# Full attention: fold and normalise with channels on partitions, row sums joined on GpSimd

## The chip, the cores and the metric

The kernel runs on one core of a Trainium2 chip. The metric is device time in microseconds (us) of one launch. Engines: PE is TensorE (PEld its weight loads), DVE is VectorE, ACT is ScalarE, POOL is GpSimd, SP is SyncE.

## The reference

Four stages work one after the other on a stream of 2 images, 64 channels, 48x48 pixels: a local attention, a full attention of three layers, a channel attention with a feed-forward part, and a state-space block. The stage that matters here is the second:

```python
def _unit(x, w1, b1, a1, w2, b2, a2, w3, b3, a3, wc, bc):
    e1 = prelu(conv1x1(x, w1, b1), a1)
    e2 = prelu(conv1x1(x, w2, b2), a2)
    asm = prelu(conv1x1(x, w3, b3), a3)
    q = e1.reshape(N, C, H * W).transpose(0, 2, 1)
    k = e2.reshape(N, C, H * W)
    score = jax.nn.softmax(jnp.matmul(q, k), axis=2)
    v = asm.reshape(N, C, H * W).transpose(0, 2, 1)
    att = jnp.matmul(score, v).transpose(0, 2, 1).reshape(N, C, H, W)
    return jax.nn.gelu(conv3x3(att, wc, bc), approximate=False)
res = x
for _ in range(3):
    res = _unit(res, ...)
return x + res
```

Here C is 64 and H * W is 2304, so the score matrix of one image and layer is 2304 x 2304.

## The kernel before, in words

`full_attention` works in six passes (3 layers x 2 images). A pass has six groups, one for each chunk of 384 query pixels (`CH`), and a group has nine steps (`STEPS_G`) of 256 keys each: 36 groups, 324 steps. Keys lie on partitions in a step, queries on the free dimension. Numbers are split into a high and a low half (`hi` and `lo`, fp32r) so that products keep near-float32 precision.

A step n goes through the engines like this. TensorE's `scores` writes the scores of 256 keys by 384 queries to two PSUM banks (lines 786 and 787, four matmuls); there are two such pairs of banks, so the scores of step n wait for `lo` of step n-2. ScalarE takes the exponential in place (917) and copies the high half to `hi` (927). VectorE subtracts to get `lo` (`low`, 1051). TensorE's `weigh` multiplies values by `hi` and `lo` (803 and 804, four matmuls) into two banks that collect over the group. GpSimd adds up `hi` over the steps in `hsum` (1147): a row sum per query, in two halves of 384.

Beside the steps run the key maxima of the group that comes 13 steps later: TensorE multiplies a block of 128 queries by up to 512 keys (`key_scores`, 760) and VectorE reduces it (`key_max`, 1036), 15 such pieces a group; `max_row` (767) turns the maxima. Projections of the next pass and the 3x3 convolution of the previous pass are `side` jobs, at fixed step numbers of a pass: `PROJ_AT` and `CONV_AT` (lines 55 and 58). The GELU of the previous pass stands at step 8 (`GELU_AT`), the taking over of x by GpSimd at steps 10 to 15 (`X_AT`).

At the end of a group g, in the iterations after its last step (`ended(i, after)` gives the group that ended `after` iterations ago):

- after 0: ScalarE's `sums` copies the two collected banks to `osum` (933).
- after 1: TensorE's `fold_up` works in three tiles of 128 queries. For each tile it multiplies a slice of `osum` as stationary operand by `fold` and by a part of the identity (816 and 817, 65 columns) and the two halves of `hsum` by ones (819, 1 column). Queries come out on partitions, with channels and the sum of weights on the free dimension. It waits for `osum` and for the last `acc` of GpSimd.
- after 2: VectorE's `normalise` takes the reciprocal of the three sums per partition (1058, 128x3) and multiplies (1062, 128x192) to `att_q`. TensorE's `turn_back` transposes `att_q` in three tiles (827), so that channels are on partitions again. ScalarE's `back_high` (940) copies the high half from PSUM to the padded image `att`.
- after 3: VectorE's `back_low` (1069) subtracts for the low half, with PSUM as an operand.

Pieces, projections, convolutions, folds, transposes and maximum rows share two PSUM banks (`BANK_M`) in turn. The order is worked out beforehand in `take`: each use has a slot, and waits (`free`) for the semaphore that tells that the previous holder of that bank is done. A fold's bank is released by `att_q`, that of a transpose by `att_lo`. Each engine works its instructions off in the order in which the code issues them, iteration by iteration (`ITERS`); on VectorE an iteration holds the side job of the iteration before, `normalise`, `back_low`, the key maxima and `low`.

Of the kernel before, what the change touches and what calls it, by code (L numbers as in the profile page):

```python
# [13 lines left out]
ALU = mybir.AluOpType  # L14
# [5 lines left out]
P = 128  # L20
# [3 lines left out]
CH = RC * W  # L24
# [27 lines left out]
NHI = 5  # L52
NLO = 3
VW = P + 2
CONV_AT = (-4, -1, 0, 3, 5, 6)
GELU_AT = 8
X_AT = 10
PROJ_AT = (13, 16, 17, 19, 21, 22, 24, 26, 29, 31, 33, 35, 38, 39, 41)
BANK_S, BANK_M, BANK_O = (0, 2), (4, 5), 6

HD = 8
# [568 lines left out]
def full_attention(nc, T, sem):  # L630

    with ExitStack() as ctx:
        def sb(name, shape, dt=F32):
            return ctx.enter_context(nc.sbuf_tensor(name, shape, dt))
# [12 lines left out]
        osum = sb("osum", [P, 2, CH])  # L647
        kmx = sb("kmx", [P, 2, TRIPLE, PIECES])
        nmax = sb("nmax", [P, 2, TRIPLE])
        inv = sb("inv", [P, 2, TRIPLE])  # L650
        att_q = sb("att_q", [P, TRIPLE, C])
        att = [sb(f"attn{b}", [P, A1, A1], F32R) for b in range(B)]
        neg = sb("neg1", [P, 2, CH])
        full = sb("full", [P, 2, CH])
        tmp = sb("tmp1", [C, 2, CH])
        fold = sb("fold", [P, C + 1])
        ones = sb("ones1", [P, 1])
        oms = sb("oms", [P, 3])
        ones_r = sb("ones_r", [P, CH], F32R)
        bias_r = sb("bias_r", [P, 3, P], F32R)  # L660
# [4 lines left out]
        S = {}  # L665
        for n in ("zero", "bias", "ones", "k_ones", "whi", "wsplit", "cwhi", "consts", "conv_w", "xhi", "x1", "ycopy",
                  "kmm", "kred", "nmax", "mrow", "mcp", "qcopy", "st", "pos", "hi", "lo", "pv", "acc", "osum",
                  "fold", "inv", "att_q", "xt", "att_hi", "att_lo",
                  "jmm", "jneg", "jfull", "jhi", "jlo", "cmm", "ctmp", "ycp", "gelu", "ydup", "xlo", "res"):
            S[n] = sem("l1_" + n)  # L670

# [49 lines left out]
        for i in ITERS:  # L721
            for j in JOBS.get(i, []):
                take_side(j)
            if ended(i, 2) is not None:
                take(("xt", ended(i, 2)), "att_lo", ended(i, 2) + 1)
            if row_of(i):
                take(("row", row_of(i)), "mcp", row_of(i) + 1)
            if ended(i, 1) is not None:
                take(("fold", ended(i, 1)), "att_q", ended(i, 1) + 1)
            take_pieces(pieces(i, 0))  # L730
            take_pieces(pieces(i, 1))

# [9 lines left out]
        with nc.Block() as block:  # L742
            @block.tensor
            def _(pe):
# [63 lines left out]
                def fold_up(g, t):  # L808
                    key = ("fold", g)
                    if t == 0:  # L810
                        free(pe, key)
                        pe.wait_ge(S["osum"], g + 1)
                        pe.wait_ge(S["acc"], (g + 1) * (STEPS_G - 1))
                    at = slice(t * P, (t + 1) * P)
                    o = PS[:, bank(key), t * (C + 1):(t + 1) * (C + 1)]
                    pe.matmul(o, osum[:, 0, at], fold[:], start=True, stop=False)
                    pe.matmul(o, osum[:, 1, at], ident[:, 0:C + 1], start=False, stop=False)
                    for h in range(2):
                        mm = pe.matmul(o[:, C:C + 1], hsum[:, g % 2, h, at], ones[:], start=False, stop=(h == 1))
                    mm.then_inc(S["fold"], 1)  # L820

                def turn_back(g):
                    key = ("xt", g)
                    free(pe, key)
                    pe.wait_ge(S["att_q"], g + 1)
                    for t in range(TRIPLE):
                        mm = pe.transpose(PS[0:C, bank(key), t * P:(t + 1) * P], att_q[:, t, :], ident[:])
                    mm.then_inc(S["xt"], 1)

                def side(j, part):  # L830
                    kind, p, c = j
# [43 lines left out]
                for i in ITERS:  # L875
                    for j in JOBS.get(i, []):
                        side(j, 0)
                    for j in JOBS.get(i, []):
                        side(j, 1)
                    for j in JOBS.get(i, []):  # L880
                        side(j, 2)
                    if ended(i, 2) is not None:
                        turn_back(ended(i, 2))
                    scores(i + 1)
                    if row_of(i):
                        max_row(row_of(i))
                    if ended(i, 1) is not None:
                        fold_up(ended(i, 1), 0)
                    if ended(i, 1) is not None:
                        fold_up(ended(i, 1), 1)  # L890
                    if ended(i, 1) is not None:
                        fold_up(ended(i, 1), 2)
                    for g, j in pieces(i, 0):
                        key_scores(g, j)
                    weigh(i - 1)
                    for g, j in pieces(i, 1):
                        key_scores(g, j)

            @block.scalar
            def _(act):  # L900
# [33 lines left out]

                def back_high(g):
                    p, c = divmod(g, NCH)
                    act.wait_ge(S["xt"], g + 1)
                    if p >= 2 and c == 0:
                        act.wait_ge(S["cmm"], NCH * (p - 1))
                    act.copy(att[p % B][0:C, 1 + RC * c:1 + RC * (c + 1), 1:1 + W],  # L940
                             PS[0:C, bank(("xt", g)), 0:CH].rearrange("p (h w) -> p h w", w=W)
                             ).then_inc(S["att_hi"], 1)

                def side(j):
# [40 lines left out]
                for i in ITERS:  # L985
                    expo(i)
                    if row_of(i - 1):
                        query_copy(row_of(i - 1))
                        max_copy(row_of(i - 1))
                    high(i)  # L990
                    for j in JOBS.get(i, []):
                        side(j)
                    if ended(i, 0) is not None:
                        sums(ended(i, 0))
                    if ended(i, 2) is not None:
                        back_high(ended(i, 2))
                    p, at = divmod(i, STEPS_G * NCH)
                    if at == GELU_AT and 1 <= p < PASSES:
                        gelu(p - 1)
# [3 lines left out]
            def _(dve):  # L1003
# [17 lines left out]
                dve.tensor_scalar(oms[:], T["slopes"][:], -1.0, 1.0, ALU.mult, ALU.add)  # L1021
                dve.memset(fold[:], 0.0).then_inc(S["zero"], 1)
                dve.wait_ge(S["zero"], 2)
                dve.tensor_tensor(fold[:, 0:C], ident[:, 0:C], ident[:, C:P], ALU.add).then_inc(S["consts"], 1)
                dve.memset(ones[:], 1.0).then_inc(S["consts"], 1)
                for b in range(B):
                    v = vt[b][:, 0:KT * VW].rearrange("p (k w) -> p k w", w=VW)
                    dve.memset(v[:, :, P:VW].bitcast(F32), 1.0)
# [25 lines left out]
                def normalise(g):  # L1054
                    r = g % 2
                    dve.wait_ge(S["fold"], TRIPLE * (g + 1))
                    o = PS[:, bank(("fold", g)), 0:TRIPLE * (C + 1)].rearrange("p (k c) -> p k c", c=C + 1)
                    dve.reciprocal(inv[:, r, :], o[:, :, C]).then_inc(S["inv"], 1)
                    dve.wait_ge(S["inv"], g + 1)
                    if g >= 1:  # L1060
                        dve.wait_ge(S["xt"], g)
                    dve.tensor_tensor(att_q[:], o[:, :, 0:C], inv[:, r, :].unsqueeze(2).broadcast_to([P, TRIPLE, C]),
                                      ALU.mult).then_inc(S["att_q"], 1)

                def back_low(g):
                    p, c = divmod(g, NCH)
                    dve.wait_ge(S["att_hi"], g + 1)
                    at = slice(1 + RC * c, 1 + RC * (c + 1))
                    dve.tensor_tensor(att[p % B][C:P, at, 1:1 + W],
                                      PS[0:C, bank(("xt", g)), 0:CH].rearrange("p (h w) -> p h w", w=W),  # L1070
                                      att[p % B][0:C, at, 1:1 + W].bitcast(F32), ALU.subtract).then_inc(S["att_lo"], 1)

                def side(j):
# [24 lines left out]
                for i in ITERS:  # L1098
                    for j in JOBS.get(i - 1, []):
                        side(j)  # L1100
                    if ended(i, 2) is not None:
                        normalise(ended(i, 2))
                    if ended(i, 3) is not None:
                        back_low(ended(i, 3))
                    for g, j in pieces(i - 1, 0):
                        key_max(g, j)
                    for g, j in pieces(i - 1, 1):
                        key_max(g, j)
                    low(i)
# [16 lines left out]
            def _(pool):  # L1126
# [7 lines left out]
                def add(n):  # L1134
# [9 lines left out]
                    else:  # L1144
                        pool.wait_ge(S["acc"], (STEPS_G - 1) * g + k - 1)
                    before = hi[:, (n - 1) % NHI].bitcast(F32) if k == 1 else hsum[:, g % 2]
                    pool.tensor_tensor(hsum[:, g % 2], before, hi[:, n % NHI].bitcast(F32), ALU.add  # L1147
                                       ).then_inc(S["acc"], 1)

                def side(j):  # L1150
                    kind, p, c = j
# [46 lines left out]
                    side(j)  # L1198
                for i in ITERS:
                    add(i - 1)  # L1200
                    p, at = divmod(i, STEPS_G * NCH)
                    for c in range(NCH):
                        if at == X_AT + c and p + 1 < PASSES:
# [793 lines left out]
```

## Time and profile before

| what | value |
|---|---|
| median of 3 runs | 1843.4 us (1830.09 to 1849.68) |
| profiled execution | 1838.67 us |
| its span, first to last instruction | 1836.9 us |
| mean granted TensorE clock | 0.859 of full speed |
| full attention within the span | some 211 to 1218 us |

Times within the trace are counted from the span's start. A granted clock of 1.00 is 2.4 GHz, one of 0.5 is 1.2 GHz. Matmuls are pipelined: the duration of one is longer than the distance to the next. In the timeline a row with "x2" or more holds several instructions in one, with the time from the first start to the last end. What stands in brackets is the idle time of the engine ahead of the row, and what ended it.

### The profile page before, as it was taken

The page shows a single profiled execution, that of the slowest core. Times are in us where ns is not written, and L with a number is a line of the kernel's source. Part 1 is how long each engine was busy: PE and PEld are TensorE (multiplying, and loading weights), DVE is VectorE, ACT ScalarE, POOL GpSimd, SP SyncE. Part 2 cuts the span into 40 slices and gives each one's busy share as a digit, 9 for nine tenths or more (in the row PEclk, how much of TensorE's full clock was granted, in tenths as well). Part 3 has the DMA queues.
Part 4 walks back from the last instruction along what each step waited for, and adds up shares of the span by engine and source line. Part 5 has one row for each costly group of instructions (what it writes and reads, how often), then busy time and mean ns, then how long its engine had stood idle before and what let it go on. Part 6 is the DMA issues. An engine that isn't in the chain of part 4 may idle for free. (4 is left out here: it accounts for less than half of the span.)

```text
span 1836.9 us, 22042 instructions
## 1 busy us (share of the span) xinstructions
PE 1591.8 (87%) x7170; PEld 1243.9 (68%) x7170; DVE 1277.0 (70%) x1921; ACT 1031.7 (56%) x1590; POOL 1000.7 (54%) x769
## 2 busy tenths in 40 slices
PE   6999889998999899999989999967798648777776
PEld 4888567898889789888978988845343225444442
DVE  4555566776777687588768758633566468999995
ACT  2222356766676677677667667731453655555554
POOL 3000438865875787498578756710495005555552
PEclk8555668998999899899989989988798558998998
DMA  3000000000000000000000000000000000000000
GB/s 69 15 0 0 1 1 1 1 1 14 1 1 1 13 1 1 13 1 1 1 14 1 1 14 1 1 13 0 1 1 0 1 0 1 1 1 1 1 1 26
DMA packets 7877, 9.83 MB, mean 5 GB/s; under 512 B 6224, under 2 KB 6496, under 8 KB 7264
## 3 DMA queue, kind: packets, MB, share of 16 engines
q1 hardware_dynamic: 7376, 6.64, 1.7%
q10 hardware_dynamic: 400, 1.93, 0.4%
q8 instruction: 53, 0.87, 0.2%
q14 instruction: 48, 0.39, 0.1%
HBM read 2.33 MB, written 1.18 MB: 2 GB/s over the span
## 5 line engine op out<-in xcount | busy, mean ns | idle before, releaser
L1147 POOL TENSOR_TENSOR hsum<-hsum,hi 128x768 f32<-128x768 f32 x252 | 463.0, 1837 | 116.8 <-ACT hi L927 85.2
L1051 DVE TENSOR_TENSOR lo<-PS,hi 128x768 fp32r<-128x768 f32 x324 | 308.5, 952 | 128.2 <-ACT hi L927 126.5
L1036 DVE TENSOR_REDUCE kmx<-PS 128x1 f32<-128x512 f32 (+1 forms) x540 | 332.1, 632 | 39.7 <-PE PS L760 36.0
L917 ACT ACTIVATE PS<-PS 128x768 f32<-128x768 f32 x324 | 259.2, 800 | 77.1 <-PE PS L787 77.0
L927 ACT CAST hi<-PS 128x768 fp32r<-128x768 f32 x324 | 259.7, 801 | 10.0
L786 PE MATMUL PS<-q_hl,k_hh 128*128 128x384 f32 x648 | 239.2, 369 | 26.4 <-DVE lo L1051 25.1
L1891 POOL TENSOR_TENSOR hc<-h,cs 128x768 f32<-128x768 f32 x96 | 175.3, 1826 | 132.3 <-DVE h L1852 126.8
L787 PE MATMUL PS<-q_hm,k_l 65*128 65x384 f32 x648 | 228.0, 352 | 0.0
L803 PE MATMUL PS<-hi,vw 128*128 128x384 f32 x648 | 225.7, 348 | 0.0
L760 PE MATMUL PS<-k_hh,q_hl 128*128 128x512 f32 (+1 forms) x540 | 221.3, 414 | 4.7 <-DVE full L1090 2.4
L804 PE MATMUL PS<-lo,vw 128*128 128x384 f32 x648 | 225.1, 347 | 0.0
L1852 DVE TENSOR_TENSOR_SCAN h<-PS,last,dbx 128x768 f32<-128x768 f32 x96 | 174.3, 1816 | 7.4 <-ACT PS L1817 6.4
L1785 PE MATMUL PS<-hc,ident 128*128 128x384 f32 x384 | 151.7, 521 | 12.5 <-DVE yt L1857 10.8
L786 PEld LDWEIGHTS PS<-q_hl,k_hh 128*128 128x128 f32 x648 | 129.4, 200 | 48.2 <-DVE lo L1051 38.4
L1817 ACT ACTIVATE PS<-dt,amat 128x768 f32<-128x768 f32 x96 | 87.2, 908 | 92.8 <-DVE h L1852 92.7
L1767 PE MATMUL PS<-bc,hot_r 128*128 128x384 f32 x192 | 64.6, 421 | 80.2 <-DVE dbx L1841 60.5
L804 PEld LDWEIGHTS PS<-lo,vw 128*128 128x128 f32 x648 | 127.1, 196 | 9.2
L787 PEld LDWEIGHTS PS<-q_hm,k_l 65*128 65x128 f32 x648 | 129.6, 200 | 3.6
L803 PEld LDWEIGHTS PS<-hi,vw 128*128 128x128 f32 x648 | 127.9, 197 | 0.2 <-DVE lo L1051 0.2
L760 PEld LDWEIGHTS PS<-k_hh,q_hl 128*128 128x128 f32 x540 | 108.1, 200 | 27.4 <-DVE full L1090 11.6
L1147 POOL TENSOR_TENSOR hsum<-hi 128x768 f32<-128x768 f32 x36 | 65.4, 1818 | 109.6 <-ACT hi L927 89.7
L1785 PEld LDWEIGHTS PS<-hc,ident 128*128 128x128 f32 x384 | 77.6, 206 | 45.3 <-issue 19.7
(320 smaller groups left out, 2893.5 us busy)
## 6 DMA issues: line engine op xcount, KB each, us to landing
y<-y SPq DMA_DIRECT2D x6, 576.0 KB, 4.4
stream<-in_x ACTq DMA_DIRECT2D x1, 1152.0 KB
out<-res SPq DMA_DIRECT2D x3, 384.0 KB, 2.3
q<-qk_h SPq DMA_DIRECT2D x8, 45.6 KB
k<-qk_h ACTq DMA_DIRECT2D x8, 45.6 KB
q<-qk_l SPq DMA_DIRECT2D x8, 45.6 KB
k<-qk_l ACTq DMA_DIRECT2D x8, 45.6 KB
nat_conv<-in_L_conv_wc SPq DMA_DIRECT2D x2, 144.0 KB
```

The lines of the kernel that those rows point to most:

```text
L760: pe.matmul(PS[:, bank(("key", g, j)), 0:at.stop - at.start], q_hl[b][:, q], k_hh[b][:, at], start=True, stop=True).then_inc(S["kmm"], 1)
L786: pe.matmul(o, k_hh[b][:, t], q_hl[b][:, chunk(c)], start=True, stop=False)
L787: mm = pe.matmul(o, k_l1[b][:, t], q_hm[:, g % 2, :], start=False, stop=True)
L803: pe.matmul(PS[:, BANK_O, 0:CH], vt[b][:, at:at + P], hi[:, n % NHI, h, :], start=first, stop=last)
L804: mm = pe.matmul(PS[:, BANK_O + 1, 0:CH], vt[b][:, at + C:at + C + P], lo[:, n % NLO, h, :], start=first, stop=last)
L917: act.activation(ps, ps, ACT.Exp).then_inc(S["pos"], 1)
L927: act.copy(hi[:, n % NHI, :, :], PS[:, BANK_S[n % 2]:BANK_S[n % 2] + 2, 0:CH]).then_inc(S["hi"], 1)
L1036: dve.tensor_reduce(kmx[:, g % 2, t, w:w + 1], PS[:, bank(("key", g, j)), 0:min(512, N - 512 * w)], AX.X, ALU.max).then_inc(S["kred"], 1)
L1051: dve.tensor_tensor(lo[:, n % NLO, :, :], PS[:, BANK_S[n % 2]:BANK_S[n % 2] + 2, 0:CH], hi[:, n % NHI, :, :].bitcast(F32), ALU.subtract).t ...
L1147: pool.tensor_tensor(hsum[:, g % 2], before, hi[:, n % NHI].bitcast(F32), ALU.add).then_inc(S["acc"], 1)
L1785: mm = pe.matmul(PS[:, BANK_Y + j, 0:CH], ident[:], hc[:, s % NB, j * CH:(j + 1) * CH], start=(s == 0), stop=(s == DS - 1))
L1891: pool.tensor_tensor(hc[:, s % NB, :], h[:, s % NB, :], cs[:, s % NB, :], ALU.mult).then_inc(s_hc, 1)
```

## The change

The fold is turned round: `fold` (now three 128x128 matrices) is the stationary operand and the collected sums are the moving one, 384 columns at a time, so that channels stay on partitions 0 to 63 and the sum of weights stands on each of the partitions 64 to 127. Three matmuls make a group's fold: two on `osum`, one on `hsum`. GpSimd first adds the two halves of `hsum` (`join`), and the third matmul waits for it. VectorE takes the reciprocal of 64x384 sums and multiplies 64x384 values to `att_f` in SBUF, two buffers in turn. The transposes are gone. `back_high` and `back_low` read `att_f` and each stand one iteration later (after 3 and after 4). The fold's bank is released by `att_f`; there is no slot for a transpose. On TensorE the fold stands ahead of `max_row`. One convolution moves from step 0 to 1, one projection from step 24 to 23.

```diff
-CONV_AT = (-4, -1, 0, 3, 5, 6)
+CONV_AT = (-4, -1, 1, 3, 5, 6)
-PROJ_AT = (13, 16, 17, 19, 21, 22, 24, 26, 29, 31, 33, 35, 38, 39, 41)
+PROJ_AT = (13, 16, 17, 19, 21, 22, 23, 26, 29, 31, 33, 35, 38, 39, 41)
...
-        inv = sb("inv", [P, 2, TRIPLE])
-        att_q = sb("att_q", [P, TRIPLE, C])
+        inv = sb("inv", [C, 2, CH])
+        att_f = sb("att_f", [C, 2, CH])
...
-        fold = sb("fold", [P, C + 1])
-        ones = sb("ones1", [P, 1])
+        fold = sb("fold", [P, TRIPLE, P])
...
-            if ended(i, 2) is not None:
-                take(("xt", ended(i, 2)), "att_lo", ended(i, 2) + 1)
+            if ended(i, 1) is not None:
+                take(("fold", ended(i, 1)), "att_f", ended(i, 1) + 1)
             if row_of(i):
                 take(("row", row_of(i)), "mcp", row_of(i) + 1)
-            if ended(i, 1) is not None:
-                take(("fold", ended(i, 1)), "att_q", ended(i, 1) + 1)
...
                     if t == 0:
                         free(pe, key)
                         pe.wait_ge(S["osum"], g + 1)
-                        pe.wait_ge(S["acc"], (g + 1) * (STEPS_G - 1))
-                    at = slice(t * P, (t + 1) * P)
-                    o = PS[:, bank(key), t * (C + 1):(t + 1) * (C + 1)]
-                    pe.matmul(o, osum[:, 0, at], fold[:], start=True, stop=False)
-                    pe.matmul(o, osum[:, 1, at], ident[:, 0:C + 1], start=False, stop=False)
-                    for h in range(2):
-                        mm = pe.matmul(o[:, C:C + 1], hsum[:, g % 2, h, at], ones[:], start=False, stop=(h == 1))
-                    mm.then_inc(S["fold"], 1)
-
-                def turn_back(g):
-                    key = ("xt", g)
-                    free(pe, key)
-                    pe.wait_ge(S["att_q"], g + 1)
-                    for t in range(TRIPLE):
-                        mm = pe.transpose(PS[0:C, bank(key), t * P:(t + 1) * P], att_q[:, t, :], ident[:])
-                    mm.then_inc(S["xt"], 1)
+                    if t == 2:
+                        pe.wait_ge(S["join"], g + 1)
+                    pe.matmul(PS[:, bank(key), 0:CH], fold[:, t, :], osum[:, t, :] if t < 2 else hsum[:, g % 2, 0, :],
+                              start=(t == 0), stop=(t == 2)).then_inc(S["fold"], 1)
...
-                    if ended(i, 2) is not None:
-                        turn_back(ended(i, 2))
                     scores(i + 1)
+                    if ended(i, 1) is not None:
+                        fold_up(ended(i, 1), 0)
                     if row_of(i):
                         max_row(row_of(i))
-                    if ended(i, 1) is not None:
-                        fold_up(ended(i, 1), 0)
...
                 def back_high(g):
-                    act.wait_ge(S["xt"], g + 1)
+                    act.wait_ge(S["att_f"], g + 1)
...
-                             PS[0:C, bank(("xt", g)), 0:CH].rearrange("p (h w) -> p h w", w=W)
+                             att_f[:, g % 2, :].rearrange("p (h w) -> p h w", w=W)
                              ).then_inc(S["att_hi"], 1)
...
+                    if ended(i, 3) is not None:
+                        back_high(ended(i, 3))
                     if ended(i, 0) is not None:
                         sums(ended(i, 0))
-                    if ended(i, 2) is not None:
-                        back_high(ended(i, 2))
...
-                dve.tensor_tensor(fold[:, 0:C], ident[:, 0:C], ident[:, C:P], ALU.add).then_inc(S["consts"], 1)
-                dve.memset(ones[:], 1.0).then_inc(S["consts"], 1)
+                dve.tensor_tensor(fold[:, 0, 0:C], ident[:, 0:C], ident[:, C:P], ALU.add).then_inc(S["consts"], 1)
+                dve.tensor_copy(fold[:, 1, 0:C], ident[:, 0:C]).then_inc(S["consts"], 1)
+                dve.memset(fold[C:C + 1, 1, C:P], 1.0)
+                dve.memset(fold[:, 2, C:P], 1.0)
...
                 def normalise(g):
                     r = g % 2
                     dve.wait_ge(S["fold"], TRIPLE * (g + 1))
-                    o = PS[:, bank(("fold", g)), 0:TRIPLE * (C + 1)].rearrange("p (k c) -> p k c", c=C + 1)
-                    dve.reciprocal(inv[:, r, :], o[:, :, C]).then_inc(S["inv"], 1)
+                    dve.reciprocal(inv[:, r, :], PS[C:P, bank(("fold", g)), 0:CH]).then_inc(S["inv"], 1)
                     dve.wait_ge(S["inv"], g + 1)
-                    if g >= 1:
-                        dve.wait_ge(S["xt"], g)
-                    dve.tensor_tensor(att_q[:], o[:, :, 0:C], inv[:, r, :].unsqueeze(2).broadcast_to([P, TRIPLE, C]),
-                                      ALU.mult).then_inc(S["att_q"], 1)
+                    if g >= 2:
+                        dve.wait_ge(S["att_hi"], g - 1)
+                    dve.tensor_tensor(att_f[:, r, :], PS[0:C, bank(("fold", g)), 0:CH], inv[:, r, :], ALU.mult
+                                      ).then_inc(S["att_f"], 1)
...
                     if ended(i, 2) is not None:
                         normalise(ended(i, 2))
-                    if ended(i, 3) is not None:
-                        back_low(ended(i, 3))
                     for g, j in pieces(i - 1, 0):
                         key_max(g, j)
+                    if ended(i, 4) is not None:
+                        back_low(ended(i, 4))
...
+                def join(g):
+                    pool.wait_ge(S["acc"], (STEPS_G - 1) * (g + 1))
+                    pool.tensor_tensor(hsum[:, g % 2, 0, :], hsum[:, g % 2, 0, :], hsum[:, g % 2, 1, :], ALU.add
+                                       ).then_inc(S["join"], 1)
...
                     add(i - 1)
+                    if ended(i, 0) is not None:
+                        join(ended(i, 0))
```

## Rows read from the trace of the kernel before

**Rows 1.** The page, busy time and share of the span by engine.
```profile
PE 1591.8 (87%) x7170; PEld 1243.9 (68%) x7170; DVE 1277.0 (70%) x1921; ACT 1031.7 (56%) x1590; POOL 1000.7 (54%) x769
```

**Rows 2.** Busy time in full attention: PE, PEld, DVE, ACT, POOL, clock, DMA, GB/s.
```profile
211.00:1218.00 1007.00, 947.29 (x5088) 835.04 (x5088) 719.93 (x1141) 684.17 (x950) 701.45 (x514) 0.92 0.02 4
```

**Rows 3.** Timeline of TensorE at a plain boundary: start, us, line, operation.
```profile
873.43 0.44 PE L786 MATMUL PS<-q_hl,k_hh 128*128 128x384 f32 x1
...
874.28 0.41 PE L816 MATMUL PS<-fold,osum 128*128 128x65 f32 x2
...
876.95 0.36 PE L760 MATMUL PS<-k_hh,q_hl 128*128 128x256 f32 x1
877.15 0.34 PE L803 MATMUL PS<-hi,vw 128*128 128x384 f32 x1
...
877.86 0.49 PE L827 MATMUL PS<-ident,att_q 128*64 128x128 f32 x3
878.10 0.42 PE L786 MATMUL PS<-q_hl,k_hh 128*128 128x384 f32 x1
...
880.04 0.34 PE L786 MATMUL PS<-q_hl,k_hh 128*128 128x384 f32 x1
...
881.91 0.38 PE L786 MATMUL PS<-q_hl,k_hh 128*128 128x384 f32 x1
```

**Rows 4.** Timeline of VectorE at the same boundary.
```profile
875.75 0.96 DVE L1051 TENSOR_TENSOR lo<-PS,hi 128x768 fp32r<-128x768 f32 x1 [1.18 <-ACT hi L927]
877.13 0.18 DVE L1058 RECIPROCAL inv<-PS 128x3 f32<-128x3 f32 x1 [0.42 <-PE PS L819]
877.34 0.36 DVE L1062 TENSOR_TENSOR att_q<-PS,inv 128x192 f32<-128x192 f32 x1
...
877.95 0.95 DVE L1051 TENSOR_TENSOR lo<-PS,hi 128x768 fp32r<-128x768 f32 x1
878.93 0.55 DVE L1069 TENSOR_TENSOR attn<-PS,attn 64x384 fp32r<-64x384 f32 x1
...
880.84 0.95 DVE L1051 TENSOR_TENSOR lo<-PS,hi 128x768 fp32r<-128x768 f32 x1
```

**Rows 5.** Timeline of TensorE in the state-space stage, float32 matmuls of 384 columns.
```profile
1559.80 0.49 PE L1785 MATMUL PS<-hc,ident 128*128 128x384 f32 x1
...
1560.82 1.45 PE L1785 MATMUL PS<-hc,ident 128*128 128x384 f32 x4
```

**Rows 6.** Groups of VectorE by line and shape, after full attention: busy, mean ns.
```profile
L1263 DVE RECIPROCAL ln_inv<-ln_sd 128x72 f32<-128x72 f32 x1 | 0.6, 603 | 0.5 <-ACT ln_sd L1279 0.5
```

**Rows 7.** Timeline of TensorE and VectorE at a boundary at iteration 29.
```profile
827.88 0.35 PE L863 MATMUL PS<-ones_r,bias_r 128*128 128x384 f32 x1
...
828.67 0.42 PE L786 MATMUL PS<-q_hl,k_hh 128*128 128x384 f32 x1
...
827.16 0.18 DVE L1058 RECIPROCAL inv<-PS 128x3 f32<-128x3 f32 x1 [0.42 <-PE PS L819]
...
831.88 0.95 DVE L1051 TENSOR_TENSOR lo<-PS,hi 128x768 fp32r<-128x768 f32 x1
```

**Rows 8.** Timeline of TensorE at a boundary at iteration 11, fold to next matmul.
```profile
770.24 0.52 PE L816 MATMUL PS<-fold,osum 128*128 128x65 f32 x2
...
775.22 0.56 PE L760 MATMUL PS<-k_hh,q_hl 128*128 128x256 f32 x1
```

**Rows 9.** Groups of GpSimd in the feed-forward part, an addition of 128x384.
```profile
L1445 POOL TENSOR_TENSOR part<-part,prod 128x384 f32<-128x384 f32 x24 | 23.9, 995 | 3.4
```

**Rows 10.** Waits of TensorE in full attention: us in total, times, longest.
```profile
PE PS L816 <- POOL hsum L1147: 4.6, 3, 2.9
```

**Rows 11.** Busy time around folds, columns as in rows 2.
```profile
385.20:388.60 3.40, 3.40 (x30) 3.25 (x29) 1.78 (x4) 3.13 (x5) 1.67 (x1) 1.00 0.00 0
388.60:392.00 3.40, 3.40 (x14) 3.08 (x13) 2.08 (x5) 1.00 (x2) 1.96 (x2) 0.50 0.00 0
...
1163.40:1166.80 3.40, 3.40 (x13) 3.04 (x12) 2.24 (x5) 1.27 (x2) 1.82 (x2) 0.50 0.00 0
```

More of the change, by code:

```diff
@@ L667, in full_attention @@
                   "kmm", "kred", "nmax", "mrow", "mcp", "qcopy", "st", "pos", "hi", "lo", "pv", "acc", "osum",
-                  "fold", "inv", "att_q", "xt", "att_hi", "att_lo",
+                  "join", "fold", "inv", "att_f", "att_hi", "att_lo",
                   "jmm", "jneg", "jfull", "jhi", "jlo", "cmm", "ctmp", "ycp", "gelu", "ydup", "xlo", "res"):
@@ L1069, in back_low @@
                     dve.tensor_tensor(att[p % B][C:P, at, 1:1 + W],
-                                      PS[0:C, bank(("xt", g)), 0:CH].rearrange("p (h w) -> p h w", w=W),
+                                      att_f[:, g % 2, :].rearrange("p (h w) -> p h w", w=W),
                                       att[p % B][0:C, at, 1:1 + W].bitcast(F32), ALU.subtract).then_inc(S["att_lo"], 1)
```

## The prediction

> **What bounds the kernel now.** I read the stages first, then one group boundary on two engines, then the prices. The busy shares of the page [rows 1] put TensorE first (87%), but that is an average over five stages. The stretch of full attention [rows 2] is 1007.0 of the 1836.9 us span: TensorE 947.3 us busy at a mean granted clock of 0.92, VectorE 719.9, GpSimd 701.5. Everything that the change touches lies there, so the question is what the engines do around a group's end (36 groups: 3 layers x 2 images x 6 chunks).
>
> The timeline shows one such boundary without a projection near, local iterations 46 to 48 of a pass [rows 3, 4]. TensorE has no gap: scores at 873.43, the fold from 874.28 until the next matmul at 876.95, weighing from 877.15, transposes at 877.86, scores at 878.10, 880.04 and 881.91. VectorE ends a lo at 876.71 (875.75+0.96), waits 0.42 for the fold, needs 0.18 for the reciprocal and 0.36 for the multiplication, and then has no idle: its next lo are at 877.95 and 880.84. This matters because a scores block waits for the lo two steps back. The lo of 877.95 ends at 878.90, the scores that need it start at 880.04: TensorE is the later one, with 1.1 us to spare. The lo of 880.84 ends at 881.79, the scores that need it start at 881.91: here VectorE is the bound. So TensorE bounds the boundary and VectorE follows within 0.1 to 1.1 us. Whatever VectorE is given beyond that is paid by TensorE.
>
> **What TensorE is spared.** Fold before: 876.95-874.28 = 2.67 us. Transposes: 878.10-877.86 = 0.24. After: three float32 matmuls of 384 columns, each two instructions; four of that shape take 1.45 us, of which the last takes 0.49 [rows 5], so (1.45-0.49)/3 = 0.32 from one to the next, 6 x 0.32 = 1.93. Spared: 2.67+0.24-1.93 = 1.0 us a boundary, 36 us in all, if TensorE could use it.
>
> **What VectorE is given.** The reciprocal goes from 128x3 to 64x384. No row shows that shape. Three elements take 0.18 [rows 4], 72 take 0.603 [rows 6]: (603-180)/69 = 6.1 ns an element, so 180+381x6.1 = 2.5 us. Bounds: below, an ordinary VectorE operation over 64x384 with a PSUM operand, 0.55 at 878.93 [rows 4]; above, the 603 ns scaled whole, x384/72 = 3.2. I take 2.5, as two rows of the same operation give the slope. The multiplication is 64x384 from PSUM now, 0.55 instead of 0.36. Together 3.1 instead of 0.58 (877.13 to 877.71 with its gap).
>
> **The boundary again, with these prices.** TensorE: fold 874.28 to 876.2, the 256-key block, weighing (0.7) to 877.0, scores to 877.7. Its next instruction is a key block that takes the PSUM bank of the fold; before, that bank was released by the multiplication at 877.7, so nothing waited. VectorE: lo ends at 876.71, reciprocal 876.75 to 879.3, multiplication to 879.9. So TensorE stands from 877.7 to 879.9, with weighing and another key block (0.23+0.7+0.23) queued behind the waiting key block. VectorE: key maximum, then the lo that was at 877.95, now 880.2 to 881.15; the scores that need it start at about 881.3 instead of 880.04 (+1.25). Two key maxima (1.2) and the next lo, 882.35 to 883.3; its scores start at 883.4 instead of 881.91: **+1.5**. The subtraction for the low half (878.93, 0.55) moves one iteration later, which is why it is not +2.0 here. From there the order repeats the old one, 1.5 us later, since neither engine has idle to give.
>
> Boundaries with projections: at local iterations 29 and 38 a projection is issued right behind the fold and takes its bank. Before, it ran at 827.88 and the scores at 828.67 [rows 7]. After: the lo before ends at 826.74 (as in the plain case, 0.42 before the old reciprocal at 827.16), reciprocal and multiplication end at 829.9, the projection needs 0.55, scores at 830.55: +1.9. The lo of 831.88 comes at about 833.0 (+1.2, the low half being gone from ahead of it). I take +1.5 again. At iteration 20 three projections follow in TensorE's queue (21, 22 and, by the edit of the list, 23 instead of 24), which leave VectorE room; from nothing to +1.4, I take +0.7. At iteration 11 TensorE runs at half clock behind the GELU: the old fold needs 775.22-770.24 = 4.98 us [rows 8], the new one 2 x 1.93 = 3.9, and VectorE's 3.1 us lies beside slow scores and weighing: -0.9. GpSimd is filling x then and ends later than TensorE would, so that I count it as 0 (bounds -0.9 and +1.5).
>
> **Pool's join, and what I cost at nothing.** The join is one 128x384 addition, 1.0 us [rows 9], 36 of them. GpSimd is 70% busy in this stage, and the fold waited for hsum only 3 times, 4.6 us in all [rows 10]. Only the third matmul of the fold waits for it, 1.3 us after the first, so the join is hidden behind two matmuls and GpSimd's idle; without that cover it is 1.0 a boundary. Behind it in GpSimd's queue stand the next group's additions and the projections' low halves. The copy to the high half moves one iteration later on ScalarE and reads SBUF: off the path, as ScalarE is 68% busy in the stage and already waited there for the transposes. The low half on VectorE stays at 0.55 (bounds 0.4 and 0.6). Larger constants at the stage's start: under 0.6 us, once. Moving a convolution from iteration 0 to 1 changes the order of the same work: 0, between -1 and +1 a pass. No DMA is added or moved past.
>
> **Sum.** Boundaries: 6 at iteration 11 (0), 5 at 20 (+0.7 = 3.5), 10 at 29 and 38 (+1.5 = 15), and 15 others, among them those of the last layer without projections (+1.5 = 22.5): **+41 us**. The profiled execution took 1838.67 us around its span of 1836.9; 1838.7+41 = **1880**. It lies 0.3% under the median of the runs, 1843.4.
>
> **The clock** is the part that I can't size well. After nine boundaries (first 388.6, last 1163.4) the granted clock falls from 1.00 to 0.5 for about 3.4 us right after the fold, with 14 matmuls where 30 ran before [rows 11]; there TensorE had no gap, only the thin matmuls of the fold (65 columns and 1). Each costs at most 1.7 us of work, up to 15 in all. The new fold is dense, which could spare these, but it is followed by a standstill of 2.2 us, which could bring as many or more. I take them as equal.
>
> **Rivals.**
> 1. *The reciprocal is as cheap as an ordinary operation* (0.55). Then the multiplication ends at 877.9, at TensorE's 877.7: nothing stands and the 36 us are gained, 1803, **faster**. It decides from where reciprocal and multiplication end within 1.5 us of the fold's end. For it: the lower bound. Against: 72 elements already take 0.603 [rows 6]. Chance 0.08.
> 2. *The delay is caught up.* Where TensorE is the bound behind the boundary, half of the 41 vanishes, and the nine falls of the clock go with the thin fold: 1838.7+20-15 = 1844. For it: the 1.1 us to spare [rows 3, 4]. Against: TensorE itself is late, and has no gap to make it up. Chance 0.14.
> 3. *The clock falls behind nearly every boundary:* 27 more x about 1.4 = +38, 1918. For it: a standstill of 2.2 us is no busier than the old fold was. Against: behind the boundary VectorE bounds, so a slow TensorE is partly free. Chance 0.15.
> 4. *The join is late:* GpSimd fills x at iterations 10 to 15 and has projections to iteration 42; if the third matmul waits 1 us at ten boundaries, 1890. Against: 3 waits in 36 before. Chance 0.08.
> The forecast itself has 0.55, with a range of its own of 1862 to 1900.
>
> **How the numbers follow.** A measurement of this kernel tells about 1% (18 us) from no change. Faster: rival 1, 0.08. Within 1%: rival 2, 0.14. Slower: the rest, 0.78. The range leaves out rival 1 and the tails of the others: 1842 to 1920.
>
> **What would show it.** Right: the reciprocal of 64x384 at about 2.5 us; TensorE idle at each plain boundary for some 2 us with the key block released by the multiplication; reciprocals one group further apart by 1.5 us; the fold at 1.9 us. Wrong: a reciprocal under 1 us, no gap behind the fold, or a fold that starts its third matmul late on GpSimd.

## The result and the profile after

The changed kernel takes 1885.0 us (median of 4 runs, 1878.8 to 1890.1), the kernel before beside it 1844.2; the quotient of these medians is 1.022, and the ratio that counts only runs in the faster of the chip's two states is 1.026, 95% interval 1.0226 to 1.0300. The profiled execution took 1886.3 us, 47.6 more than that of before; the forecast was +41 and 1880.

The page's first part, to be held against [rows 1]: TensorE 20 us less busy, VectorE 92 us more, and the span 47.7 us longer.

```profile
PE 1571.7 (83%) x6414; PEld 1183.4 (63%) x6414; DVE 1368.7 (73%) x1923; ACT 1031.7 (55%) x1590; POOL 1041.8 (55%) x805
```

VectorE's groups by line and shape in full attention (busy us, mean ns of one, idle before them). The reciprocal takes 2559 ns, the multiplication 549, the low half 616.

```profile
L1042 DVE RECIPROCAL inv<-PS 64x384 f32<-64x384 f32 x36 | 92.1, 2559 | 26.5 <-PE PS L812 25.9
...
L1053 DVE TENSOR_TENSOR attn<-att_f,attn 64x384 fp32r<-64x384 f32 x36 | 22.2, 616 | 1.2
L1046 DVE TENSOR_TENSOR att_f<-PS,inv 64x384 f32<-64x384 f32 x36 | 19.8, 549 | 1.2
```

A plain boundary of the last layer, where no projection is near: the timeline of TensorE (compare [rows 3]) ...

```profile
1160.69 1.53 PE L812 MATMUL PS<-osum,fold 128*128 128x384 f32 x4
1162.06 0.81 PE L812 MATMUL PS<-hsum,fold 128*128 128x384 f32 x2
1162.41 0.58 PE L757 MATMUL PS<-k_hh,q_hl 128*128 128x256 f32 x1
...
1163.53 0.34 PE L783 MATMUL PS<-q_hl,k_hh 128*128 128x384 f32 x1
...
1166.30 0.50 PE L757 MATMUL PS<-k_hh,q_hl 128*128 128x512 f32 x1 [1.90 <-DVE att_f L1046]
...
1167.97 0.52 PE L783 MATMUL PS<-q_hl,k_hh 128*128 128x384 f32 x1
```

... and of VectorE (compare [rows 4]).

```profile
1162.11 0.96 DVE L1036 TENSOR_TENSOR lo<-PS,hi 128x768 fp32r<-128x768 f32 x1 [1.18 <-ACT hi L910]
1163.10 2.56 DVE L1042 RECIPROCAL inv<-PS 64x384 f32<-64x384 f32 x1
1165.69 0.55 DVE L1046 TENSOR_TENSOR att_f<-PS,inv 64x384 f32<-64x384 f32 x1
...
1166.50 0.94 DVE L1036 TENSOR_TENSOR lo<-PS,hi 128x768 fp32r<-128x768 f32 x1
...
1168.82 0.95 DVE L1036 TENSOR_TENSOR lo<-PS,hi 128x768 fp32r<-128x768 f32 x1
```

Read them together. The fold is 1.72 us long (1160.69 to 1162.41) and waits for nothing. The reciprocal starts right behind the lo, holds VectorE and the fold's PSUM bank until 1166.24 with the multiplication, and TensorE stands for 1.90 us before the key block that takes this bank. The next lo comes 4.39 us after the one before it, where [rows 4] have 2.20. Then, at 1167.97, a 384-column matmul takes 0.52 instead of 0.34: the clock has fallen.

TensorE's waits in the stage (us in total, times, longest) show this standstill at 34 of 36 boundaries, and the wait for the joined sums ([rows 10]) once:

```profile
PE PS L757 <- DVE att_f L1046: 41.7, 24, 1.9
PE PS L783 <- DVE lo L1036: 27.1, 14, 4.3
PE PS L835 <- DVE att_f L1046: 13.1, 5, 2.6
PE PS L848 <- DVE att_f L1046: 13.1, 5, 2.6
...
PE PS L812 <- POOL hsum L1136: 0.9, 1, 0.9
```

The two rows of 13.1 us are projections that are queued right behind the fold, at iterations 29 and 38. One of these, at iteration 38 of the second pass:

```profile
535.08 0.34 PE L801 MATMUL PS<-lo,vw 128*128 128x384 f32 x1
538.03 0.44 PE L835 MATMUL PS<-bias_r,ones_r 128*128 128x384 f32 x1 [2.62 <-DVE att_f L1046]
...
539.01 0.40 PE L840 MATMUL PS<-w3lo,x_hl 128*128 128x64 f32 x1
...
540.08 0.67 PE L783 MATMUL PS<-q_hl,k_hh 128*128 128x384 f32 x1
...
546.38 0.67 PE L783 MATMUL PS<-q_hl,k_hh 128*128 128x384 f32 x1
```

After 2.62 us of standstill come twelve matmuls of 64 columns, and from 539.0 the clock is at half speed. The windows (columns as in [rows 2]) show how long, and beside it the stretch behind the plain boundary above:

```profile
539.00:552.70 13.70, 13.70 (x50) 13.31 (x49) 6.98 (x12) 5.79 (x9) 6.53 (x6) 0.50 0.01 1
1167.00:1170.40 3.40, 3.40 (x12) 3.20 (x12) 3.08 (x5) 0.88 (x2) 0.97 (x1) 0.51 0.00 0
```

The same standstill of 2.6 us and the same twelve matmuls stand at iteration 38 of five passes, and the half clock there lasts 13.7, 13.7, 3.4, 6.8 and 3.4 us, so that they alone don't set its length. The distances to the next reciprocal are 33.0 us in the first two passes and 28.3 to 29.8 in the others, against 25.4 before. At iteration 29, where a projection's matmuls have 384 columns, the half clock lasts 3.4 or 6.8 us.

Where the time went, by place. Each figure is the sum, over the six passes, of the distance from the reciprocal of that boundary to the next one, after minus before (the starts of the 36 reciprocals, 281.6 to 1206.5 before and 278.2 to 1253.4 after). The middle column is what the prediction gives for the same place.

| boundary at iteration | predicted, us | measured, us |
|---|---|---|
| 11 | 0 | -8.9 |
| 20 | +5.0 | +6.1 |
| 29 | +9.0 | +18.3 |
| 38 | +9.0 | +26.1 |
| 47 | +9.0 | +5.7 |
| 2 of the next pass (none behind the last) | +9.0 | +2.9 |
| ahead of the first and behind the last | 0 | -2.7 |
| sum (before rounding) | +41 | +47.6 |

In the last pass alone, which has no projections, the two distances behind iterations 20 and 29 go from 20.94 and 20.92 to 23.47 and 23.47, +2.5 each. In this stage the records show half clock in 28 stretches, 147 us, instead of 16, 102 us.

### The profile page after: what moved, and what is told of

It reads as the page before. It is cut to its first block and busy times, and to the rows that moved or that the text cites. A ratio compares the mean times of both kernels' runs of the same rounds, so it can differ in the third digit from the quotient of the medians.

```text
span 1884.6 us, 20531 instructions
## 1 busy us (share of the span) xinstructions
PE 1571.7 (83%) x6414; PEld 1183.4 (63%) x6414; DVE 1368.7 (73%) x1923; ACT 1031.7 (55%) x1590; POOL 1041.8 (55%) x805
## 3 DMA queue, kind: packets, MB, share of 16 engines
q10 hardware_dynamic: 400, 1.93, 0.4%
## 5 line engine op out<-in xcount | busy, mean ns | idle before, releaser
L757 PE MATMUL PS<-k_hh,q_hl 128*128 128x512 f32 (+1 forms) x540 | 237.5, 443 | 45.1 <-DVE att_f L1046 41.7
L1042 DVE RECIPROCAL inv<-PS 64x384 f32<-64x384 f32 x36 | 92.1, 2559 | 26.5 <-PE PS L812 25.9
L939 ACT ACTIVATE neg<-PS 128x384 f32<-128x384 f32 x90 | 44.3, 492 | 111.6 <-PE PS L852 62.8
```

Of the source, the lines that this page charges most:

```text
L757: pe.matmul(PS[:, bank(("key", g, j)), 0:at.stop - at.start], q_hl[b][:, q], k_hh[b][:, at], start=True, stop=True).then_inc(S["kmm"], 1)
```

## The experiments

Ratios are against the kernel before on the same chip, with 95% intervals.

**e1: the division made cheap.**

```
-   dve.reciprocal(inv[:, r, :], PS[C:P, bank(("fold", g)), 0:CH])
+   dve.tensor_scalar(inv[:, r, :], PS[C:P, bank(("fold", g)), 0:CH], 0.0, 1.0e-3, ALU.mult, ALU.add)
```

> The changed kernel with the reciprocal replaced by an ordinary VectorE operation of the same shape that writes a constant, so the division by the row sums is left out. Theory (the long reciprocal is the price, the dense fold a gain): TensorE's 1.0 us a boundary becomes usable and the standstill goes, 1800 to 1815 us against 1844 before. Rival (the price lies in the moved steps, the join or the fold itself): it stays within 15 us of the changed kernel's 1885.

1802.4 against 1835.3 us: 0.982 (0.9781 to 0.9859). One instruction of 559 ns in place of 2559 takes 83 us from the changed kernel and makes it faster than the one before:

```profile
L1042 DVE TENSOR_SCALAR inv<-PS 64x384 f32<-64x384 f32 x36 | 20.1, 559 | 38.6 <-PE PS L812 38.2
```

The half-clock stretches are 5, all behind the GELU. So the new fold costs nothing by itself; all of the loss hangs on the reciprocal's length, and the falls of the clock are its consequence. In the last pass, without projections, a boundary takes 20.95 us, as it did before (20.9): the 1.0 us spared on TensorE is spent there on a wait for VectorE's lo.

```profile
1138.06 0.44 PE L783 MATMUL PS<-q_hl,k_hh 128*128 128x384 f32 x1 [0.99 <-DVE lo L1036]
```

The gain of 33 us on the kernel before lies in the passes with projections. It has the size of the half clock that is gone (102 us before, 34 here, at most 34 us of TensorE's work); that it is this alone isn't shown.

**e2: the standstill filled,** to keep the clock up.

```
-   for h in range(2):
+   for h in (0, 1) * (3 if k == 3 and n > STEPS_G else 1):
```

> The changed kernel with the scores of each group's fourth step issued three times over (same operands, same result, two of them for nothing), 1.4 us of TensorE work put into the standstill. Theory (about 1 us at some 20 boundaries is the half clock that follows the standstill): the low stretches go and the time falls to 1860 to 1870 us although TensorE does more. Rival (VectorE alone sets the boundary): 1885 or a few us above, with the granted clock better but of no use.

1889.6 us, 1.029 (1.0253 to 1.0328): a miss. The stretches at half clock halve (28 to 14, 147 to 85 us) and the time stays. In the last pass there is none left, and a boundary still takes 22.95 against 23.47 after and 20.93 before: of the 2.5 us there, 2.0 are VectorE's and 0.5 the clock's. The added matmuls lie within the standstill there, as TensorE still waits 0.5 us for `att_f` behind them. At iterations 29 and 38 the distances stay long (27 to 33 us); what the added matmuls themselves cost there isn't told apart.

**e3: both job lists as before.**

```
-CONV_AT = (-4, -1, 1, 3, 5, 6)
+CONV_AT = (-4, -1, 0, 3, 5, 6)
...
-PROJ_AT = (13, 16, 17, 19, 21, 22, 23, 26, 29, 31, 33, 35, 38, 39, 41)
+PROJ_AT = (13, 16, 17, 19, 21, 22, 24, 26, 29, 31, 33, 35, 38, 39, 41)
```

> The changed kernel with both job lists as before (convolution at step 0, projection at step 24). Theory (the lists are not the price): within 8 us of 1885. Rival (the moved jobs cost): 1865 or less.

1890.9 us, 1.0298 (1.026 to 1.0335). The change's two moves in the lists aren't the price.

**e4: the kernel before with an extra reciprocal** of 64x384 in VectorE's queue after the bank is released.

```
+   junk = sb("junk1", [C, CH])
...
+   dve.reciprocal(junk[:], ones_r[0:C, :].bitcast(F32))
```

> The kernel before with one more reciprocal of 64x384 on VectorE behind the multiplication that releases the fold's bank; its result isn't used. Theory (VectorE's own time counts, as it follows TensorE by 0.1 to 1.1 us): 36 x (2.55 less about 1 us to spare) = +45 to +65, 1890 to 1910. Rival (only holding the PSUM bank costs, VectorE's time is hidden): within 10 us of 1844.

1899.9 us, 1.0352 (1.0307 to 1.0397), +64.6. TensorE's wait for the fold's bank is not needed for the loss: 91.2 us put into VectorE's queue cost 0.7 us each, with the old fold and its bank already released. TensorE now stands for a bank that a key maximum holds, which is queued behind the reciprocal; so e4 shows that VectorE's time counts, and not that no bank is waited for.

```profile
1182.62 0.50 PE L761 MATMUL PS<-k_hh,q_hl 128*128 128x512 f32 x1 [1.45 <-DVE kmx L1037]
```

**e5: the inverse on ScalarE,** exp(-ln x).

```
+   act.activation(inv[:, r, :], PS[C:P, bank(("fold", g)), 0:CH], ACT.Ln)
...
+   act.activation(inv[:, r, :], inv[:, r, :], ACT.Exp, scale=-1.0)
...
-   dve.reciprocal(inv[:, r, :], PS[C:P, bank(("fold", g)), 0:CH])
```

> The changed kernel with the inverse of the sums made on ScalarE as exp(-ln(sum)), two operations of 64x384 behind the high half; VectorE's multiplication stands behind its lo, and TensorE weighs ahead of the key block that takes the fold's bank. Theory (VectorE's long reciprocal is the price): 1805 to 1825 us, faster than the kernel before. Rival (any late release of the fold's bank costs the same): 1850 or more. If ScalarE loads a table at each of the two functions, about 2.6 us a boundary more and above 1850 for that reason; the table loads in the profile tell that apart.

1939.0 us, 1.0564 (1.0528 to 1.06): a miss that tells nothing on VectorE, for ScalarE's groups show two table loads at every boundary, 92 us in all:

```profile
L926 ACT ACT_TABLE_LOAD x36 | 46.2, 1283 | 0.6
L928 ACT ACT_TABLE_LOAD x36 | 46.2, 1283 | 0.6
```

**e6: no projection right behind a fold** in the changed kernel.

```
-PROJ_AT = (13, 16, 17, 19, 21, 22, 23, 26, 29, 31, 33, 35, 38, 39, 41)
+PROJ_AT = (13, 16, 17, 19, 21, 22, 23, 26, 31, 32, 33, 35, 40, 41, 42)
```

> The changed kernel with the projections of steps 29, 31, 38, 39 and 41 at 31, 32, 40, 41 and 42, so that none takes the bank of a fold. Theory (a projection right behind the fold, and the half clock that the thin ones of 64 columns keep up behind the standstill, make the boundaries at 29 and 38 cost 3 to 5 us instead of 1.5): 5 passes x 2 to 5 us less, 1860 to 1875. Rival (only VectorE's 2.56 us count, wherever the projections stand): within 6 us of 1885.

1866.4 us, 1.0164 (1.0129 to 1.0199), 19 us less than the changed kernel's 1885. The distances behind 29 and 38 in the passes with projections, 27.3 to 33.0 us in the changed kernel, are 25.4 to 27.7 here; the half clock of the stage falls from 147 to 99 us, and the standstill is that of a plain boundary everywhere:

```profile
PE PS L757 <- DVE att_f L1046: 61.3, 34, 1.9
```

**e7: the reciprocal over half of the queries.**

```
-   dve.reciprocal(inv[:, r, :], PS[C:P, bank(("fold", g)), 0:CH])
+   dve.reciprocal(inv[:, r, 0:CH // 2], PS[C:P, bank(("fold", g)), 0:CH // 2])
```

> The changed kernel with the reciprocal over the first 192 queries alone, used for both halves, so the second half is divided by wrong sums. The reciprocal is then about 1.38 us. Theory (there is a knee where multiplication and reciprocal end 1.5 us behind the fold; beyond it each us on VectorE costs about one): 1825 to 1840, between 1802 (0.55 us) and 1885 (2.56 us). Rival (the cost comes by the mere presence of a wait on the fold's bank): 1865 or more.

1830.6 us, 0.9972 (0.9938 to 1.0005).

```profile
L1042 DVE RECIPROCAL inv<-PS 64x192 f32<-64x192 f32 x36 | 48.9, 1359 | 32.1 <-PE PS L812 31.4
```

With e1 and the changed kernel this is a dose and its answer: 0.56, 1.36 and 2.56 us a boundary give 1802, 1831 and 1885 us. The first 0.80 us more cost (1831-1802)/36 = 0.8 us a boundary, the next 1.20 cost (1885-1831)/36 = 1.5. By interpolation the change would have been level with the kernel before at about 1.5 us. A plain boundary of the last pass without half clock takes 20.95 us (e1), 21.73 (e7) and 22.95 (e2, with the full reciprocal): VectorE's time is paid there one for one. The steeper second step of the whole kernel comes with the half clock, 10 stretches and 65 us in e7 against 28 and 147.

**e8: a fourth fold matmul instead of GpSimd's join.**

```
-   pe.wait_ge(S["join"], g + 1)
+   pe.wait_ge(S["acc"], (g + 1) * (STEPS_G - 1))
+   pe.matmul(PS[:, bank(key), 0:CH], fold[:, t, :], hsum[:, g % 2, 1, :], start=False, stop=False)
...
-   join(ended(i, 0))
```

> The changed kernel without the join on GpSimd: a fourth matmul of the fold adds the second half of the sums. Theory (join hidden, TensorE waits for it 0.9 us in the whole run; the fourth matmul is 0.64 us in front of the reciprocal, which starts behind a lo that ends later than that): within 8 us of 1885. Rival (the join delays GpSimd and with it the folds): 1870 or less.

1903.6 us, 1.0372 (1.0333 to 1.0412): 19 us worse than the changed kernel, a miss. VectorE's wait for the fold, in the changed kernel and in this one (each from its own waits of VectorE):

```profile
DVE inv L1042 <- PE PS L812: 25.9, 16, 3.3
```

```profile
DVE inv L1043 <- PE PS L813: 46.0, 36, 4.5
```

With three matmuls the fold ends just before the lo does, and the reciprocal follows without a gap at 20 boundaries; 0.65 us more and VectorE waits at all 36. It idles 20 us more and the kernel is 19 us longer: what the fold takes longer ahead of the reciprocal delays VectorE, and TensorE's standstill behind it stays (1.7 us). The join on GpSimd is a part of the change that pays.

**e9: the inverse on ScalarE with one table set,** loaded by hand at the stage's start and behind each GELU; the normalising moves behind the next lo, and TensorE weighs ahead of the key block that takes the fold's bank.

```
+   act.preload_act_table_set("natural_log_exp_and_others")
...
+   row_inverse(ended(i, 2))
...
-   dve.reciprocal(inv[:, r, :], PS[C:P, bank(("fold", g)), 0:CH])
```

> The inverse on ScalarE as before (exp(-ln(sum))), with the one table set that holds both functions loaded by hand ahead of the stage and behind each GELU, so that no boundary loads a table; output as the reference's. Theory (with the table loads gone ScalarE's two operations of 0.5 us take the place of VectorE's 2.56): 1805 to 1825 us, below the kernel before. Rival (a wait of TensorE on ScalarE and VectorE in turn costs as much as the reciprocal did): 1850 or more.

1848.2 us, 1.0067 (1.0042 to 1.0092): 37 us better than the change, but a miss, close to the rival's 1850. One thing that holds it back is in the timeline of VectorE ...

```profile
1145.53 2.10 DVE L1068 TENSOR_TENSOR attn<-att_f,attn 64x384 fp32r<-64x384 f32 x1
1147.65 0.69 DVE L1038 TENSOR_REDUCE kmx<-PS 128x1 f32<-128x512 f32 x1
```

... beside that of GpSimd in the same stretch.

```profile
1145.38 1.82 POOL L1146 TENSOR_TENSOR hsum<-hsum,hi 128x768 f32<-128x768 f32 x1 [0.23 <-ACT hi L913]
1147.67 1.80 POOL L1146 TENSOR_TENSOR hsum<-hsum,hi 128x768 f32<-128x768 f32 x1 [0.46 <-ACT hi L913]
```

The subtraction for the low half starts inside an addition of GpSimd, which ends at 1147.20, and is itself done 0.43 us later, 2.10 us after its start. Before the change the same subtraction had one operand in PSUM and took 0.55 us in all 36 places; now both lie in SBUF. The Trainium skill, "SBUF — State Buffer" (section "SBUF: two separate sides"), says that a VectorE operation with two SBUF inputs and a GpSimd operation that reads SBUF hold their shared port by turns, each for a whole instruction; these rows agree. In the changed kernel the subtraction fell into an operation of GpSimd seldom (7 of 36 took over 0.6 us, mean 0.616), here it takes 1.13 us in the mean, 20 us of VectorE more than 36 of 0.56 would. TensorE pays for it: the lo behind that subtraction comes late, and the scores wait for it.

```profile
1149.27 0.69 PE L783 MATMUL PS<-q_hl,k_hh 128*128 128x384 f32 x1 [2.53 <-DVE lo L1053]
```

Plain boundaries of the last pass take 24.5 to 25.8 us here, with some half clock in them, against 20.95 in e1.

**e10: e9 with the lists of e6.**

```
-PROJ_AT = (13, 16, 17, 19, 21, 22, 23, 26, 29, 31, 33, 35, 38, 39, 41)
+PROJ_AT = (13, 16, 17, 19, 21, 22, 23, 26, 31, 32, 33, 35, 40, 41, 42)
```

> The same with the projections of steps 29, 31, 38, 39 and 41 at 31, 32, 40, 41 and 42. Theory (the projections behind the fold cost by the standstill and the half clock; with little standstill left there is little to win): within 8 us of the kernel with one table. Rival (a projection behind a fold costs by itself): 10 to 20 us less.

1837.2 us against 1837.6, 0.9997 (0.9976 to 1.0018): 11 us less than e9, as the rival had it, and level with the kernel before. The low half now takes 1.37 us in the mean, 49 us of VectorE:

```profile
L1068 DVE TENSOR_TENSOR attn<-att_f,attn 64x384 fp32r<-64x384 f32 x36 | 49.2, 1368 | 1.1
```

**e11: the kernel before with its projections moved in the same way.**

```
-PROJ_AT = (13, 16, 17, 19, 21, 22, 24, 26, 29, 31, 33, 35, 38, 39, 41)
+PROJ_AT = (13, 16, 17, 19, 21, 22, 24, 26, 31, 32, 33, 35, 40, 41, 42)
```

> The kernel before with one edit: its projections move from iterations 29, 31, 38, 39, 41 to 31, 32, 40, 41, 42, as in the version of the changed kernel that gained 19 us by it. Nothing is left out. Theory: the place right behind a fold is dear only where VectorE holds the fold's bank for 3 us; before, a projection there started 0.2 us after the multiplication's end, so the time stays within 6 us of the kernel before (ratio 0.997 to 1.003). Rival: the thin projection matmuls behind the thin fold cost at any length of the division; then 8 to 15 us are gained (ratio 0.992 to 0.996) and this version beats both kernels.

1835.6 us, 0.9992 (0.9973 to 1.0011). What the place right behind the fold costs goes with how long the fold's bank is held: from the fold's end to the multiplication's it is 0.61 us before, 1.9 to 2.4 in e9 and 3.2 to 3.4 in the changed kernel, and moving the projections away gained nothing, 11 and 19 us.

**e12: e10 with the low half on GpSimd.**

```
-   dve.wait_ge(S["att_hi"], g - 1)
+   dve.wait_ge(S["att_lo"], g - 1)
...
-   dve.tensor_tensor(att[p % B][C:P, at, 1:1 + W],
+   pool.wait_ge(S["acc"], (STEPS_G - 1) * (n // STEPS_G) + n % STEPS_G)
+   pool.tensor_tensor(att[p % B][C:P, at, 1:1 + W],
...
+   pool.wait_ge(S["att_lo"], g + 1)
```

> The version with ScalarE's inverse and the projections away from the fold (e10, 1837.2 us, ratio 0.9997), with one more edit: the subtraction for the low half, 64x384 with both operands in SBUF, moves from VectorE to GpSimd, which waits for its own additions before it and for it after it. In e10 VectorE's took 49.2 us in 36 (mean 1.37 us, 18 of them over 1.5 us, beside GpSimd's additions), where the same shape with a PSUM operand took 0.55 each before the change. Nothing is left out. Theory: those 49 us are VectorE time that counts, at some 0.7 to 1 us of time for one, as between e1, e7 and the changed kernel; GpSimd (74% busy in the stage) takes 36 x 1.0 us in its idle time: 1790 to 1812, ratio 0.974 to 0.986, faster than both kernels. Rival: GpSimd is now the one that is late, as its additions stand behind the wait for the high half: the fold waits for hsum in most of 36 boundaries, and the time is 1830 to 1870.

1809.5 us against 1837.7, 0.9842 (0.9814 to 0.987): faster than both kernels, with all of the computation in it. The page's first part, GpSimd's new group and the fold's wait for GpSimd:

```profile
PE 1534.7 (85%) x6414; PEld 1143.1 (63%) x6414; DVE 1256.3 (70%) x1851; ACT 1066.5 (59%) x1664; POOL 1071.1 (59%) x841
```

```profile
L1150 POOL TENSOR_TENSOR attn<-att_f,attn 64x384 fp32r<-64x384 f32 x36 | 33.9, 942 | 14.5 <-ACT attn L935 10.0 <-ACT hi L913 0.4
```

```profile
PE PS L812 <- POOL hsum L1141: 16.4, 11, 4.0
```

On GpSimd the subtraction takes 0.94 us, and the fold waits for GpSimd 16.4 us in all, not at most boundaries as the rival had it. A plain boundary of the last pass now takes 20.7 us, 0.2 less than before and 3.8 less than in e10. The gain on the kernel before, 28 us, has the size of the half clock that is gone: 41 us in 8 stretches instead of 102 in 16, at most 31 us of work. It isn't shown to be this alone.

## Why the prediction was right, and where it wasn't

- **The cause and the sign** were right. VectorE follows TensorE so closely at a boundary that what it is given is paid: e1 and e7 take VectorE time away, e4 adds it to the kernel before and e8 delays it, and the time follows.
- **The reciprocal:** 2.5 us from the slope between two rows, 2.56 measured. The multiplication is as forecast (0.55). The estimate of 3.2 us from the repeat count in the Trainium skill, "VectorE: DVE Perf Modes" ("First, the fixed hardware budget"), differs from this measurement, which decides.
- **TensorE's part:** fold 1.93 (six times 0.32 is 1.92), measured 1.72; standstill 2.2, measured 1.9.
- **The plain boundary:** +1.5, measured +2.5 in the last pass, of which 2.0 are VectorE's delay and 0.5 the clock's (e2). The step that failed is that the low half's move to a later iteration "is why it is not +2.0 here": the subtraction is still in VectorE's queue within the same group, and the full 2.0 were paid. Where convolutions lie near (47 and 2), measured +1.0 and +0.6 a boundary: there it was too large.
- **Iterations 29 and 38:** "I take +1.5 again" is the step that failed most. In the five passes with projections they cost 3.1 and 5.1 a boundary. The prediction had computed a delay of 1.9 there, took 1.5, and gave nothing for the clock that falls behind the standstill (2.6 us). At 38 the cost was +2.9 with 3.4 us of half clock and +7.6 with 13.7. e6 moves the projections away and regains 19 us; e11 shows that the place was harmless before. How the rest divides between the longer standstill and the clock isn't shown.
- **Iteration 11:** counted as 0, measured -1.5 a boundary; the bound of -0.9 was too narrow. The half clock behind the GELU is shorter with the new fold (6.8 us instead of 10.2 or 13.7 in the passes that have one; 6.8 also in e1, e6 and e8, 10.2 or 13.7 also in e4 and e11, which have the old one).
- **The clock "as equal":** 28 stretches, 147 us, instead of 16, 102 us: at most 22 us of work more, a large part of the 47.6, for which the sum had nothing. The dense fold does spare the falls behind the thin one (none there in e1), but the standstill brings more. The rival of the clock at nearly every boundary didn't come, nor did the two that the reciprocal is cheap or the delay caught up; e1's 1802 us meets the 1803 that the prediction worked out for the first of them, but by luck: that sum was 1.0 us of TensorE at each of 36 boundaries, and a plain one gained nothing.
- **The join** is hidden (0.9 us once), as forecast; what wasn't seen is that the 0.65 us that it spares TensorE is needed, as the fold ends only just ahead of VectorE's lo (e8).
- **The low half "stays at 0.55":** 0.616. Its second operand had moved from PSUM to SBUF, and the prediction looked at its size only. In the change this is 2 us; in e10, taking it off VectorE gained 28 us (e12).

So the forecast's total, +41 against +47.6 in the profile and +40.8 in the medians, is by luck nearer than its terms: what 29 and 38 cost above it (26 us) was largely given back at 11, 47 and 2 (18 us). Of the 46 us by which e9 is longer than e1, e10 regains 11 by moving the projections and e12 another 28 by taking the low half off VectorE; 7 stay open, and as e1 has both in place the parts need not add up.

## What to carry to other kernels

The reciprocal's time went by its elements per partition here (0.18 us for 3, 0.60 for 72, 1.36 for 192, 2.56 for 384): turning a layout so that a row sum stands on every channel's partition multiplied it by 128 here (3 to 384). When an engine follows the bound one within a microsecond, work moved onto it is paid nearly in full, and what waits behind the bank that it holds is to be looked at by what runs next. An operand's move from PSUM to SBUF is an edit of its own on VectorE, as it can then meet GpSimd.

## What the runs showed of the hardware that wasn't expected

- A VectorE subtraction of 64x384 with both operands in SBUF took 0.56 us alone and up to 2.1 us beside a GpSimd addition (e9), ending 0.4 us after that addition; with one operand in PSUM it took 0.55 always.
- Alternating Ln and Exp on ScalarE loaded a table before each, 1.283 us a time; one set loaded by hand served both, and the loads at the boundaries went away.
- Behind a standstill of 2.62 us, twelve matmuls of 64 columns were followed by 13.7 us at a clock of 0.50 in two passes, though TensorE was busy for 13.31 of them, and by 3.4, 6.8 and 3.4 us in three others with the same instructions. Why they differ isn't shown.
